# Sorted experts of the last layer: the first product with the weights as the stationary side, its result already transposed

## The chip, the cores and the metric

One core of a Trainium2 chip runs the whole program. The metric is device time in microseconds (us), the median of several executions. The core has a TensorE (PE: matmuls, and PEld: its weight loads), a VectorE (DVE), a ScalarE (ACT), a GpSimd (POOL) and a SyncE (SP, which here only issues transfers), and 16 DMA engines. The engines run side by side and meet at semaphores.

## The reference, cut to what matters

The program is a network of six blocks over 1024 tokens of width 512. The last block is a mixture of 8 experts with the best 2 taken for each token, plus a shared expert:

```python
def _moe_forward(x, router_w, w1, w2, shared_gate_up, shared_down, shared_gate_w):
    b, t, d = x.shape                       # 32, 32, 512
    xf = x.reshape(-1, d)                   # 1024 tokens
    probs = jax.nn.softmax(xf @ router_w, axis=-1)
    topw, topi = jax.lax.top_k(probs, K)    # K = 2 of E = 8
    combine = jnp.zeros((n, E)).at[jnp.arange(n)[:, None], topi].add(topw)
    h = jax.nn.silu(jnp.einsum('nd,edf->nef', xf, w1))     # w1: 8 x 512 x 512
    ye = jnp.einsum('nef,efd->ned', h, w2)                 # w2: 8 x 512 x 512
    routed = jnp.einsum('ne,ned->nd', combine, ye)
    gu = xf @ shared_gate_up
    ...
    return (routed + shared).reshape(b, t, d)
```

For one token and one chosen expert that is: y = silu(x w1) w2, all in float32.

## The kernel before, in words

The kernel computes the expert products only for the pairs of token and expert that the router chose. The 2048 pairs are sorted by expert into NT = 23 tiles of 128 rows; each tile belongs to one expert. GpSimd scatters the token rows into a DRAM array of tiles (`xs_dram`), SyncE loads tile after tile back, the results go tile by tile to `ys_dram`, and GpSimd gathers them from there at the end.

Every float32 product of this kernel is split: each operand is written as a high part rounded to F32R and a low part (the rest), and `split_product` (lines 758 to 760) issues three matmuls: high by high, high by low, low by high. `nc.tensor.matmul(out, a, b)` loads `a`, 128 x 128, as the stationary side and moves the columns of `b`. In the rows of the profile the moved tile stands first and the stationary one second, so `Wh,XTh` is weights moved over tokens held.

A weight matrix is a unit of 512 x 512, 1 MB. For the tiles there is a ring of four slots (`NW6`; two of them appear in the rows as `W`, `Wh`, `Wl`, two as `pool_area`, `W6h`, `W6l`). SyncE loads a unit (line 612) after DVE has split the one before it in the slot; ACT rounds it (`split_high`, line 1239), DVE takes the rest (`split_low`, line 1666). Each tile takes two units, w1 and w2 of its expert. Tile inputs have three buffers (`XS`, loaded by line 717).

For tile i the work is:

- xt: PE transposes the 128 x 512 tile in four 128 x 128 pieces into a PSUM bank (`transpose_rows`, line 1187); ACT writes the high part XTh (line 1514), DVE the low part XTl (line 1679).
- m1: `tile_product` (line 1190) with XTh, XTl held and w1 moved, 512 columns a matmul: 4 pieces of the inner dimension by 3, that is 12 matmuls into one bank, rows of the result on the partitions. ACT applies silu from PSUM into `HS` (line 1520).
- mt: PE transposes `HS`, again four pieces (line 1187); ACT writes HTh (line 1514), DVE HTl (line 1679).
- m2: `tile_product` with HTh, HTl held and w2 moved, 12 matmuls; ACT copies the result out (line 1528), SyncE stores it (line 722).

Each engine runs its program in the order written. In iteration i PE does m1(i), xt(i+1), m2(i-1), mt(i). ACT does silu(i), XTh(i+1), the high part of w1 of tile i+2, the copy of m2(i-1), HTh(i), the high part of w2 of tile i+1. DVE does XTl(i+1), the low part of that w1, HTl(i), the low part of that w2. SyncE issues in iteration i the tile i+2, then w1 of tile i+4 (when DVE has split w1 of tile i+2), the store of tile i-1, and w2 of tile i+3 (when DVE has split w2 of tile i+1). `plan()` (line 155) lists the PSUM banks in the order in which PE fills them, and which engine empties each; a bank is used again eight fills later.

Of the kernel before, what the change touches and what calls it, by code (L numbers as in the profile page):

```python
# [8 lines left out]
ACT = mybir.ActivationFunctionType  # L9
# [7 lines left out]
P = 128  # L17
D = 512
C = D // P
# [20 lines left out]
NT = (TOK * TOP + E * (P - 1)) // P  # L40
NW6 = 4
NXS, NHS, NYS = 3, 2, 3
# [112 lines left out]
def plan():  # L155
    J = Jobs()
# [132 lines left out]
    J.add(("xt", 0), "dve", split=True)  # L289
    for i in range(NT + 1):  # L290
        if i < NT:
            J.add(("m1", i), "act", unit=f"6.w1.{i}")
        if i + 1 < NT:
            J.add(("xt", i + 1), "dve", split=True)
        if i >= 1:
            J.add(("m2", i - 1), "act", unit=f"6.w2.{i - 1}")
        if i < NT:
            J.add(("mt", i), "dve", split=True)
    for t in range(T):
        J.add(("os", t), "dve", unit="5.down")  # L300
    return J
# [2 lines left out]
def build(nc, x, ctx, ctx_t, ctx_last, mask, units, vecs, rows, scalars, small, small2, jbd, con, dis, xs_dram, ys_dram, out):  # L304
    J = plan()

    with ExitStack() as stack:
# [23 lines left out]
        XTh = nc.alloc_sbuf_tensor_at("XTh", [P, 2, D], F32R, offset=tile_at(0))  # L331
        XTl = nc.alloc_sbuf_tensor_at("XTl", [P, 2, D], F32R, offset=tile_at(2))
        HTh = nc.alloc_sbuf_tensor_at("HTh", [P, 2, D], F32R, offset=tile_at(4))
        HTl = nc.alloc_sbuf_tensor_at("HTl", [P, 2, D], F32R, offset=tile_at(6))
# [49 lines left out]
        HS = A3t[:, NXS:NXS + NHS, :]  # L384
# [26 lines left out]
        ready = sem("ready")  # L411
        act_drained = sem("act_drained")
        dve_drained = sem("dve_drained")
# [18 lines left out]
        high = sem("high")  # L432
# [17 lines left out]
        act_step = sem("act_step")  # L450
# [45 lines left out]
                tmps[key] = len(tmps) + 1  # L496

        ring = [key for key in J.hi if key[0] == "h1"]
        silu_done = lambda i: J.drain["m1", i][1]
        y_copied = lambda i: J.drain["m2", i][1]  # L500

        def banks(key, n=1):
            b = J.bank[key]
            return PS[:, b, :] if n == 1 else PS[:, b:b + n, :]
# [241 lines left out]
        def _(pe):  # L746
# [83 lines left out]
            def wait(key):  # L830
                pe.wait_ge(*after(key))
# [3 lines left out]
            for g in range(G):  # L835
                for t in range(g * TG, g * TG + TG):
                    transpose_tile("t1", t, xn, XNB["t1"])
                w = wait_unit("0.wq")
# [5 lines left out]
            w = wait_unit("0.wk")  # L844
# [12 lines left out]
            for t in range(T + 1):  # L857
                if t < T:
                    wait(("qk", t // TG, C - 1))
                    wait_banks(("s", t))  # L860
                    for j in range(PB):
                        b = t * PB + j
                        pe.wait_ge(ctx_t_in[b % NCT], 16 * (b // NCT + 1))
                        for c in range(C):
                            mm = nc.tensor.matmul(banks(("s", t))[j * SEQ:(j + 1) * SEQ, 0:KEYS],  # L865
                                                  QK[:, c, b * SEQ:(b + 1) * SEQ], CT[b % NCT][:, c, 0:KEYS],
                                                  start=(c == 0), stop=(c == C - 1))
                        mm.then_inc(s_batch if j < PB - 1 else ready, 1)
                if t >= 1:
# [12 lines left out]
                    for j in range(PB):  # L882
                        b = v * PB + j
                        pe.wait_ge(ctx_in[b % NCK], 16 * (b // NCK + 1))
                        for k in range(KT):
                            mm = nc.tensor.matmul(bk[j * SEQ:(j + 1) * SEQ, :], PT1[:, v % 2, k * P + j * SEQ:k * P + (j + 1) * SEQ],  # L886
                                                  CK[b % NCK][:, k, :], start=(k == 0), stop=(k == KT - 1), skip_group_check=True)
# [8 lines left out]
            w = wait_unit("0.wv")  # L896
# [36 lines left out]
            for t in range(T):  # L933
                pe.wait_ge(qk_scaled, T + 1)
                wait_banks(("kq", t))
                for i in range(2):
                    mm = nc.tensor.transpose(banks(("kq", t))[0:R, i * P:(i + 1) * P], qk2[:, t, i * R:(i + 1) * R], ident)
# [6 lines left out]
            for t in range(T):  # L944
                wait(("A", t))
                wait_banks(("d", t))
                for c in range(C):
                    mm = nc.tensor.matmul(banks(("d", t))[:, c * P:(c + 1) * P], HH[:, t, c * P:(c + 1) * P], AT[:, t, :],
                                          start=True, stop=True)
                mm.then_inc(ready, 1)  # L950
            w = wait_unit("1.proj")
# [7 lines left out]
            for b in range(4):  # L959
                w = wait_unit(f"1.w1.{b}")  # L960
# [45 lines left out]
            w = wait_unit("2.k")  # L1006
            for g in range(G):
                feature_major(("k3",), w, T1, g)
            w = wait_unit("2.v")
# [16 lines left out]
            for b in range(4):  # L1026
                if b == 0:
                    per_token_rows("grow", T1, "wg")
                w = wait_unit(f"2.w1.{b}")
# [24 lines left out]
            for key, w in ((("kl",), wk), (("vl",), wv)):  # L1054
                wait_banks(key)
                for c in range(C):
                    mm = split_product(banks(key), cut(cl, slice(None), slice(c * BATCH, c * BATCH + P)),
                                       cut(w, slice(None), c, slice(None)), c == 0, c == C - 1)
# [3 lines left out]
            for m in range(C):  # L1062
                mm = nc.tensor.transpose(banks(("klt",))[:, m * BATCH:(m + 1) * BATCH], KLR[0:BATCH, m * P:(m + 1) * P], ident[0:BATCH, 0:BATCH])
# [9 lines left out]
            for b in range(BATCH + 1):  # L1073
                if b < BATCH:
# [4 lines left out]
                    for m in range(C):  # L1079
                        for c in range(C):  # L1080
                            mm = split_product(bk[:, m, :], cut(wk, slice(None), c, slice(m * P, (m + 1) * P)),
                                               cut(ct, slice(None), c, slice(None)), c == 0, c == C - 1)
                    mm.then_inc(ready, 1)
                    context_values(b, ct, 0)
                if b >= 1:
# [4 lines left out]
                    for k in range(KT):  # L1090
                        for hl in range(HG):
                            mm = nc.tensor.transpose(bk[:, k, hl * P:(hl + 1) * P], S4[v % 2][:, hl, k * P:(k + 1) * P], ident)  # L1092
# [3 lines left out]
                    for hl in range(HG):  # L1096
                        mm = nc.tensor.transpose(bk[0:1, hl * P:(hl + 1) * P], S4[v % 2][:, hl, KT * P:KEYS], ident)
# [35 lines left out]
            w = wait_unit("4.k")  # L1133
# [7 lines left out]
            w = wait_unit("4.v")  # L1141
# [19 lines left out]
            w = wait_unit("5.gate")  # L1161
# [21 lines left out]
            def transpose_rows(key, src):  # L1183

                wait_banks(key)
                for c in range(C):
                    mm = nc.tensor.transpose(banks(key)[:, c * P:(c + 1) * P], src[:, c * P:(c + 1) * P], ident)  # L1187
                mm.then_inc(ready, 1)

            def tile_product(key, unit, pair, i):  # L1190

                w = wait_unit(unit)
                wait_banks(key)
                for c in range(C):
                    mm = split_product(banks(key), cut(pair, slice(None), i % 2, slice(c * P, (c + 1) * P)),
                                       cut(w, slice(None), c, slice(None)), c == 0, c == C - 1)
                mm.then_inc(ready, 1)

            def transpose_in(i):
                pe.wait_ge(xs_in[i % NXS], 16 * (i // NXS + 1))  # L1200
                transpose_rows(("xt", i), XS[:, i % NXS, :])

            transpose_in(0)
            for i in range(NT + 1):
                if i < NT:
                    wait(("xt", i))
                    tile_product(("m1", i), f"6.w1.{i}", (XTh, XTl), i)
                if i + 1 < NT:
                    transpose_in(i + 1)
                if i >= 1:  # L1210
                    wait(("mt", i - 1))
                    tile_product(("m2", i - 1), f"6.w2.{i - 1}", (HTh, HTl), i - 1)
                if i < NT:
                    wait(("m1", i))
                    transpose_rows(("mt", i), HS[:, i % NHS, :])
            w = wait_unit("5.down")
            for t in range(T):
                wait(("su", t // TG, C - 1))
# [3 lines left out]
        def _(act):  # L1222
            own = [0]
# [288 lines left out]
            def high_tile(key, dst, i):  # L1512
                act.wait_ge(ready, J.ready[key])
                nc.scalar.copy(dst[:, i % 2, :], banks(key)).then_inc(high, 1)

            high_tile(("xt", 0), XTh, 0)
            for i in range(NT + 1):
                if i < NT:
                    act.wait_ge(ready, J.ready["m1", i])
                    nc.scalar.activation(HS[:, i % NHS, :], banks(("m1", i)), ACT.Silu).then_inc(act_drained, 1)  # L1520
                if i + 1 < NT:
                    high_tile(("xt", i + 1), XTh, i + 1)
                if i >= 1:
                    split_high(TILE0 + 2 * i + 3)
                    act.wait_ge(ready, J.ready["m2", i - 1])
                    if i - 1 >= NYS:
                        act.wait_ge(ys_out[(i - 1) % NYS], 16 * ((i - 1) // NYS))
                    nc.scalar.copy(YS[:, (i - 1) % NYS, :], banks(("m2", i - 1))).then_inc(act_drained, 1)
                if i < NT:
                    high_tile(("mt", i), HTh, i)  # L1530
                    split_high(TILE0 + 2 * i + 4)

        @block.gpsimd
# [53 lines left out]
        def _(dve):  # L1587
# [8 lines left out]
            def step(ins):  # L1596
                steps[0] += 1
                ins.then_inc(dve_step, 1)
# [72 lines left out]
            def low(key, pair, at, src=None, bias=None):  # L1671

                dve.wait_ge(high, J.hi[key])
                hi, lo = pair[0][at], pair[1][at]
                src = banks(key) if src is None else src
                if len(hi.shape) == 3:
                    src = src.rearrange("p (c n) -> p c n", c=C)
                if bias is None:
                    nc.vector.tensor_tensor(lo, src, hi.bitcast(F32), ALU.subtract).then_inc(dve_drained, 1)  # L1679
                else:  # L1680
                    nc.vector.scalar_tensor_tensor(lo, src, bias, hi.bitcast(F32), ALU.add, ALU.subtract).then_inc(dve_drained, 1)
# [426 lines left out]
            def low_tile(key, pair, i):  # L2108
                low(key, pair, (A_, i % 2, A_))

            low_tile(("xt", 0), (XTh, XTl), 0)
            for i in range(NT + 1):
                if i + 1 < NT:
                    low_tile(("xt", i + 1), (XTh, XTl), i + 1)
                if i >= 1:
                    split_low(TILE0 + 2 * i + 3)
                if i < NT:
                    low_tile(("mt", i), (HTh, HTl), i)
                    split_low(TILE0 + 2 * i + 4)
            for t in range(T):  # L2120
                for k in range(TOP):
# [65 lines left out]
```

## Time and profile before

| | |
|---|---|
| median of 3 runs | 1882.12 us (1880.67 to 1891.25) |
| the profiled execution | 1885.22 us, its span 1883.4 us |
| granted TensorE clock, mean over the span | 0.92 of full speed |
| PE busy | 1650.8 us, 88% |
| PE weight loads busy | 1337.6 us, 71% |
| DVE busy | 944.4 us, 50% |
| ACT busy | 646.0 us, 34% |
| DMA queue of SyncE | 160.62 MB, 24.5% of 16 engines' span |

A row of a group of instructions gives the line, the engine, what is written from what, the shape and the count; then the total busy time, the mean of one in ns, and the idle time before them with what ended it.
### The profile page before, as it was taken

The page shows a single profiled execution, that of the slowest core. Times are in us where ns is not written, and L with a number is a line of the kernel's source. Part 1 is how long each engine was busy: PE and PEld are TensorE (multiplying, and loading weights), DVE is VectorE, ACT ScalarE, POOL GpSimd, SP SyncE. Part 2 cuts the span into 40 slices and gives each one's busy share as a digit, 9 for nine tenths or more (in the row PEclk, how much of TensorE's full clock was granted, in tenths as well). Part 3 has the DMA queues.
Part 4 walks back from the last instruction along what each step waited for, and adds up shares of the span by engine and source line. Part 5 has one row for each costly group of instructions (what it writes and reads, how often), then busy time and mean ns, then how long its engine had stood idle before and what let it go on. Part 6 is the DMA issues. An engine that isn't in the chain of part 4 may idle for free.

```text
span 1883.4 us, 37877 instructions
## 1 busy us (share of the span) xinstructions
PE 1650.8 (88%) x16852; PEld 1337.6 (71%) x16852; DVE 944.4 (50%) x1370; ACT 646.0 (34%) x1138; POOL 143.2 (8%) x144
## 2 busy tenths in 40 slices
PE   4988789999965899998999999999799649878887
PEld 3734678887754788877888888888677547756665
DVE  5322774336135464563555555555551445566675
ACT  2211153334331412222443333333324112266661
POOL 1300610001000100030000000000030001300003
PEclk9989789999985999999999999999899658988899
DMA  5297001110110011111111111111201000488884
GB/s 200 79 363 294 1 23 51 45 61 35 45 47 4 23 45 45 45 53 50 58 57 53 52 52 52 52 35 35 74 18 54 4 5 1 149 305 309 316 299 151
DMA packets 60128, 171.41 MB, mean 91 GB/s; under 512 B 6432, under 2 KB 23328, under 8 KB 49600
## 3 DMA queue, kind: packets, MB, share of 16 engines
q1 hardware_dynamic: 57408, 160.62, 24.5%
q0 software_dynamic: 2560, 8.39, 1.4%
q8 instruction: 133, 2.18, 0.5%
q14 instruction: 27, 0.22, 0.0%
HBM read 150.57 MB, written 18.35 MB: 90 GB/s over the span
## 4 chain that ended last, share of the span: by engine, by line
PE 74%; DVE 8%; issue 8%; DMA 5%; ACT 3%; POOL 2%; SPq 0%; DVEq 0%; POOLq 0%; ACTq 0%
PE PS L758 20%; PE PS L759 19%; PE PS L760 19%; DMA pool_area<-xs_dram 3%; PE PS L986 2%; PE PS L1123 2%; PE PS L1092 2%; PE PS L865 1%; PE PS L1125 1%; PE PS L886 1%; PE PS L1000 1%; PE PS L1107 1%; DVE bns L1601 1%; PE PS L1187 1%; PE PS L773 1%
## 5 line engine op out<-in xcount | busy, mean ns | idle before, releaser
L758 PE MATMUL PS<-T1h,Wh 128*128 128x512 f32 x512 | 205.5, 401 | 17.0 <-DVE T1l L1679 11.9
L759 PE MATMUL PS<-T1l,Wh 128*128 128x512 f32 x512 | 203.3, 397 | 0.0
L760 PE MATMUL PS<-T1h,Wl 128*128 128x512 f32 x512 | 203.1, 397 | 0.0
L1666 DVE TENSOR_TENSOR Wl<-W,Wh 128x2048 fp32r<-128x2048 f32 x58 | 132.8, 2291 | 126.6 <-ACT Wh L1239 126.6
L1239 ACT CAST Wh<-W 128x2048 fp32r<-128x2048 f32 x58 | 110.6, 1908 | 144.0 <-PE PS L760 132.1
L1539 POOL TENSOR_TENSOR rs<-ve,half 128x1 f32<-128x1 f32 (+1 forms) x64 | 50.2, 784 | 1427.9 <-DVE ve L1616 1096.5
L758 PE MATMUL PS<-CTh,Wh 128*128 128x256 f32 x512 | 148.1, 289 | 0.6 <-ACT SCP L1427 0.6
L759 PE MATMUL PS<-CTl,Wh 128*128 128x256 f32 x512 | 144.6, 282 | 0.0
L760 PE MATMUL PS<-CTh,Wl 128*128 128x256 f32 x512 | 144.5, 282 | 0.0
L2002 DVE COPY pool_area<-PS 128x512 f32<-128x512 f32 x64 | 44.3, 692 | 165.7 <-PE PS L760 165.7
L758 PEld LDWEIGHTS PS<-T1h,Wh 128*128 128x128 f32 x512 | 99.0, 193 | 39.2 <-DVE T1l L1679 13.0
L758 PE MATMUL PS<-Wh,B1h 128*128 128x512 f32 x320 | 126.6, 396 | 0.0
L760 PE MATMUL PS<-Wh,B1l 128*128 128x512 f32 x320 | 124.7, 390 | 0.0
L759 PE MATMUL PS<-Wl,B1h 128*128 128x512 f32 x320 | 124.6, 389 | 0.0
L760 PEld LDWEIGHTS PS<-T1h,Wl 128*128 128x128 f32 x512 | 98.6, 193 | 21.3
L759 PEld LDWEIGHTS PS<-T1l,Wh 128*128 128x128 f32 x512 | 99.0, 193 | 20.5
L758 PE MATMUL PS<-Wh,CTh 128*128 128x512 f32 x256 | 103.4, 404 | 0.0
L760 PE MATMUL PS<-Wh,CTl 128*128 128x512 f32 x256 | 100.2, 391 | 0.0
L759 PE MATMUL PS<-Wl,CTh 128*128 128x512 f32 x256 | 100.1, 391 | 0.0
L758 PEld LDWEIGHTS PS<-CTh,Wh 128*128 128x128 f32 x512 | 97.7, 191 | 2.3 <-issue 1.0
L759 PEld LDWEIGHTS PS<-CTl,Wh 128*128 128x128 f32 x512 | 98.0, 191 | 0.0
L760 PEld LDWEIGHTS PS<-CTh,Wl 128*128 128x128 f32 x512 | 97.9, 191 | 0.0
(316 smaller groups left out, 3408.6 us busy)
## 6 DMA issues: line engine op xcount, KB each, us to landing
W<-units_dram SPq DMA_DIRECT2D x58, 1024.0 KB, 5.2
pool_area<-units_dram SPq DMA_DIRECT2D x23, 1024.0 KB, 5.6
pool_area<-ctx_t_dram SPq DMA_DIRECT2D x32, 512.0 KB, 4.1
T1f<-ctx_dram SPq DMA_DIRECT2D x25, 512.0 KB, 7.0
H<-ctx_t_dram SPq DMA_DIRECT2D x15, 516.0 KB, 7.9
T1f<-ctx_t_dram SPq DMA_DIRECT2D x12, 516.0 KB, 7.6
xs_dram<-pool_area SPq DMA_DIRECT2D x23, 256.0 KB, 2.5
pool_area<-xs_dram SPq DMA_DIRECT2D x23, 256.0 KB, 5.6
```

What stands on the lines that cost most here:

```text
L758: nc.tensor.matmul(out_, a[0], b[0], start=first, stop=False)
L759: nc.tensor.matmul(out_, a[0], b[1], start=False, stop=False)
L760: return nc.tensor.matmul(out_, a[1], b[0], start=False, stop=last)
L773: mm = nc.tensor.transpose(o_[:, c * P:(c + 1) * P], src(t)[:, c * P:(c + 1) * P], ident)
L865: mm = nc.tensor.matmul(banks(("s", t))[j * SEQ:(j + 1) * SEQ, 0:KEYS], QK[:, c, b * SEQ:(b + 1) * SEQ], CT[b % NCT][:, c, 0:KEYS], start= ...
L986: mm = nc.tensor.matmul(bk[js, hl, hb * SEQ:(hb + 1) * SEQ], a[hs, hb, ts], k[hs, hb, ts], start=(i == 0), stop=(i == len(pairs) - 1))
L1092: mm = nc.tensor.transpose(bk[:, k, hl * P:(hl + 1) * P], S4[v % 2][:, hl, k * P:(k + 1) * P], ident)
L1123: nc.tensor.matmul(out_, Vb[v % 2][:, k, hs], PT4[v % 2][:, k, ps], start=(k == 0), stop=False)
L1239: nc.scalar.copy(high_w(u), raw(u)).then_inc(w_high, 1)
L1539: nc.gpsimd.tensor_tensor(rs[:, t, 0:n], ve[:, t, 0:n], half[:, 0:n], ALU.pow).then_inc(power_ready, 1)
L1666: nc.vector.tensor_tensor(low_w(u), raw(u), high_w(u).bitcast(F32), ALU.subtract).then_inc(w_split, 1)
L2002: nc.vector.tensor_copy(Vb[b % 2][:, k, :], banks(("v4", b, k))).then_inc(dve_drained, 1)
```

## The change

The first expert product of each tile is turned round. In the new `hidden_product` w1 is the stationary side, cut into 16 pieces of 128 x 128 (4 pieces m of the hidden dimension by 4 pieces c of the inner one), and the 128 token columns of XTh, XTl are moved. There are 16 x 3 = 48 matmuls of 128 columns, and the hidden tile comes out transposed: hidden features on the partitions, four quarters of one bank. silu is applied to this tile, ACT then rounds it from `HS` in SBUF to HTh and waits for its own silu first; DVE takes the low part from `HS`. The four transposes mt and their bank are gone, 23 tiles long. The bank of m1 is now released by DVE's low part and not by silu. ACT writes HTh(i) straight behind silu(i), ahead of XTh(i+1); DVE writes HTl(i) ahead of XTl(i+1). m2(i-1) waits for what was mt(i-1) and now is m1(i-1), both of them the drain by DVE. SyncE's and GpSimd's programs stay as they are.

```diff
@@ plan()
-            J.add(("m1", i), "act", unit=f"6.w1.{i}")
+            J.add(("m1", i), "dve", unit=f"6.w1.{i}", split=True)
         if i + 1 < NT:
             J.add(("xt", i + 1), "dve", split=True)
         if i >= 1:
             J.add(("m2", i - 1), "act", unit=f"6.w2.{i - 1}")
-        if i < NT:
-            J.add(("mt", i), "dve", split=True)
@@ block.tensor
+            def hidden_product(i):
+
+                key = ("m1", i)
+                w = wait_unit(f"6.w1.{i}")
+                wait_banks(key)
+                for m in range(C):
+                    for c in range(C):
+                        mm = split_product(banks(key)[:, m * P:(m + 1) * P], cut(w, slice(None), c, slice(m * P, (m + 1) * P)),
+                                           cut((XTh, XTl), slice(None), i % 2, slice(c * P, (c + 1) * P)), c == 0, c == C - 1)
+                mm.then_inc(ready, 1)
...
                     wait(("xt", i))
-                    tile_product(("m1", i), f"6.w1.{i}", (XTh, XTl), i)
+                    hidden_product(i)
                 if i + 1 < NT:
                     transpose_in(i + 1)
                 if i >= 1:
-                    wait(("mt", i - 1))
+                    wait(("m1", i - 1))
                     tile_product(("m2", i - 1), f"6.w2.{i - 1}", (HTh, HTl), i - 1)
-                if i < NT:
-                    wait(("m1", i))
-                    transpose_rows(("mt", i), HS[:, i % NHS, :])
@@ block.scalar
                     act.wait_ge(ready, J.ready["m1", i])
-                    nc.scalar.activation(HS[:, i % NHS, :], banks(("m1", i)), ACT.Silu).then_inc(act_drained, 1)
+                    if i >= NHS:
+                        act.wait_ge(dve_drained, J.drain["m1", i - NHS][1])
+                    step(nc.scalar.activation(HS[:, i % NHS, :], banks(("m1", i)), ACT.Silu))
+                    act.wait_ge(act_step, own[0])
+                    nc.scalar.copy(HTh[:, i % 2, :], HS[:, i % NHS, :]).then_inc(high, 1)
...
-                    high_tile(("mt", i), HTh, i)
                     split_high(TILE0 + 2 * i + 4)
@@ block.vector
             for i in range(NT + 1):
+                if i < NT:
+                    low(("m1", i), (HTh, HTl), (A_, i % 2, A_), HS[:, i % NHS, :])
                 if i + 1 < NT:
                     low_tile(("xt", i + 1), (XTh, XTl), i + 1)
                 if i >= 1:
                     split_low(TILE0 + 2 * i + 3)
                 if i < NT:
-                    low_tile(("mt", i), (HTh, HTl), i)
                     split_low(TILE0 + 2 * i + 4)
```

## Rows read from the trace of the kernel before

**Rows 1.** The page: busy times, and the chain that ended last, by engine.
```profile
PE 1650.8 (88%) x16852; PEld 1337.6 (71%) x16852; DVE 944.4 (50%) x1370; ACT 646.0 (34%) x1138; POOL 143.2 (8%) x144
PE 74%; DVE 8%; issue 8%; DMA 5%; ACT 3%; POOL 2%; SPq 0%; DVEq 0%; POOLq 0%; ACTq 0%
```
**Rows 2.** Timeline, PE, first and last tiles: start us, length us, engine, line.
```profile
1656.83 0.80 PE L758 MATMUL PS<-Wh,XTh 128*128 128x512 f32 x1 [2.52 <-DVE XTl L1679]
1661.03 0.60 PE L1187 MATMUL PS<-cst,pool_area 128*128 128x128 f32 x4
...
1847.80 0.50 PE L758 MATMUL PS<-Wh,HTh 128*128 128x512 f32 x1 [1.45 <-DVE HTl L1679]
```
**Rows 3.** Timeline, PE, one period of two tiles.
```profile
1768.36 0.66 PE L1187 MATMUL PS<-cst,pool_area 128*128 128x128 f32 x4 [2.29 <-DMA pool_area<-xs_dram]
1768.77 0.63 PE L758 MATMUL PS<-W6h,HTh 128*128 128x512 f32 x1
...
1772.50 0.39 PE L758 MATMUL PS<-W6h,HTh 128*128 128x512 f32 x1
...
1773.20 0.60 PE L1187 MATMUL PS<-cst,pool_area 128*128 128x128 f32 x4
1773.55 0.48 PE L758 MATMUL PS<-W6h,XTh 128*128 128x512 f32 x1
...
1776.41 0.60 PE L1187 MATMUL PS<-cst,pool_area 128*128 128x128 f32 x4
...
1785.32 0.66 PE L1187 MATMUL PS<-cst,pool_area 128*128 128x128 f32 x4 [2.32 <-DMA pool_area<-xs_dram]
```
**Rows 4.** Two stretches of 17 us: length, busy PE PEld DVE ACT POOL, PEclk, DMA share, GB/s.
```profile
1758.00:1775.00 17.00, 14.71 (x66) 11.70 (x65) 11.82 (x9) 11.70 (x13) 0.00 (x0) 0.90 0.88 308
1775.00:1792.00 17.00, 14.68 (x66) 11.67 (x65) 11.81 (x9) 11.69 (x13) 0.00 (x0) 0.90 0.86 310
```
**Rows 5.** Who waited for whom, 1656 to 1850 us: us in total, times, longest.
```profile
PE PS L1187 <- DMA pool_area<-xs_dram: 25.7, 11, 3.5
```
**Rows 6.** Timeline, SyncE's issues of a weight unit and of a tile behind it.
```profile
1779.69 0.35 SPq L612 DMA_DIRECT2D pool_area<-units_dram  x1
1780.09 1.07 SPq L717 DMA_DIRECT2D pool_area<-xs_dram  x1
```
**Rows 7.** Groups of instructions by line, 1656 to 1851 us.
```profile
L1666 DVE TENSOR_TENSOR Wl<-W,Wh 128x2048 fp32r<-128x2048 f32 x22 | 50.4, 2292 | 16.6 <-ACT Wh L1239 16.6
L1239 ACT CAST Wh<-W 128x2048 fp32r<-128x2048 f32 x22 | 42.1, 1914 | 0.0
L1679 DVE TENSOR_TENSOR HTl<-PS,HTh 128x512 fp32r<-128x512 f32 x23 | 15.8, 688 | 8.0 <-ACT HTh L1514 8.0
L1520 ACT ACTIVATE pool_area<-PS 128x512 f32<-128x512 f32 x23 | 13.8, 599 | 13.1 <-PE PS L760 13.1
L1514 ACT CAST HTh<-PS 128x512 fp32r<-128x512 f32 x23 | 13.6, 592 | 0.3 <-PE PS L1187 0.3
```
**Rows 8.** Timeline, PE: F32R products with 256 columns moved, first and last of 39.
```profile
999.83 0.28 PE L758 MATMUL PS<-CTh,Wh 128*128 128x256 f32 x1
...
1004.39 0.28 PE L760 MATMUL PS<-CTh,Wl 128*128 128x256 f32 x1
```
**Rows 9.** Timeline, weight loads: two F32R loads behind the transposes of xt.
```profile
1756.59 0.19 PEld L758 LDWEIGHTS PS<-W6h,XTh 128*128 128x128 f32 x1
1756.70 0.19 PEld L759 LDWEIGHTS PS<-W6l,XTh 128*128 128x128 f32 x1
```
**Rows 10.** Timeline, weight loads of unsplit float32 products with 8 columns moved.
```profile
1618.31 1.87 PEld L1177 LDWEIGHTS PS<-tiny,jb 128*128 128x128 f32 x16
```
**Rows 11.** Unsplit float32 with 512 columns moved, 8 records, four products.
```profile
1442.65 3.60 PE L1140 MATMUL PS<-pool_area,jb 128*128 128x512 f32 x8
```
**Rows 12.** Timeline, weight loads of unsplit float32 products at the granted clock 0.5.
```profile
239.21 3.11 PEld L948 LDWEIGHTS PS<-pool_area 128*128 128x128 f32 x14
```
**Rows 13.** DMA of the stretch 1660 to 1850 us: volume, and issues of tiles.
```profile
DMA packets 11925, 53.83 MB, mean 283 GB/s; under 512 B 1328, under 2 KB 1328, under 8 KB 6704
pool_area<-xs_dram SPq DMA_DIRECT2D x20, 256.0 KB, 5.6
```

More of the change, by code:

```diff
@@ L498, in build @@
         ring = [key for key in J.hi if key[0] == "h1"]
-        silu_done = lambda i: J.drain["m1", i][1]
         y_copied = lambda i: J.drain["m2", i][1]
```

## The prediction

> **What bounds the kernel now.** I read the page first. The chain that ended last is 74% PE, and PE is busy 88% of the span, so work added to PE is work on the path, unless PE waits for something else in that place [rows 1]. The next step is to find the stretch that the change touches: from the first m1 start at 1656.83 us to the last m2 start at 1847.80 [rows 2]. With the last product (2.86 us, below) it ends at 1850.66, so the stretch is 193.8 us for 23 tiles. Nothing outside it is changed.
>
> Inside it the timeline of PE repeats every two tiles: 1768.36 to 1785.32 is 16.96 us, 8.48 us a tile [rows 3]. Read by distances of starts at full clock, a product of 12 matmuls takes 1773.55 to 1776.41 = 2.86 us, four transposes 1776.41 to the next product 0.35 us. A tile has two of each, 6.42 us, a pair of tiles 12.84. The other 4.1 us are two things. PE idles before the first transposes, 2.3 us as the row gives it (2.5 from where the last product's columns end), and behind this pause the granted clock is 0.5: the ten matmuls from 1768.77 to 1772.50 take 3.73 us where 2.28 would do, 1.45 more. The rest, some 0.15 us, is the slower transposes in the same place. The stretches of 17 us show a clock of 0.90 throughout [rows 4]. The idle time is a wait for the tile's transfer, 25.7 us in 11 waits [rows 5]: SyncE issues the tile behind a 1 MB weight unit at 1780.09 and PE starts on it at 1785.32 [rows 6]. The DMA engines are 0.86 to 0.88 busy at 308 to 310 GB/s [rows 4]. A tile moves 2 x 1 MB and 2 x 256 KB = 2.62 MB, so even at a share of 1.0 (350 GB/s, worked out as 308/0.88) it needs 7.5 us. So this stage is bound by the weights' transfers and their ring, and PE has 2 us of slack a tile. PE's slack is what the change spends. ACT (two casts of 1.91, three or four steps of 0.6) and DVE (2 x 2.29 + 2 x 0.69 = 5.96 us) stay below both [rows 7].
>
> **What the change removes.** mt goes: four transposes and the step to the next product, 0.35 us of PE a tile [rows 3]. No new tile of work appears on ACT or DVE: silu, the cast to HTh and the low part keep their shapes, only read from `HS` instead of PSUM; I price that at nothing, since ACT and DVE each have over 2 us free a tile.
>
> **What it adds.** m1 has 48 matmuls of 128 columns instead of 12 of 512. The moved columns are the same, 6144, but each matmul now has its own load of 128 x 128 weights. No row shows F32R with 128 columns moved, so its start distance is bounded:
>
> - From below: F32R with 512 columns takes 0.228 us (2.86 us for 12, less about 0.13 for the step from the transposes), with 256 columns (1004.39 - 999.83)/38 = 0.120 [rows 3, 8]. The difference of 256 columns is 0.107 us; carried on to 128 columns it is 0.067. That holds only if the weight load is no limit.
> - The weight load: behind the transposes, where the array has nothing else to do, two F32R loads start at 1756.59 and 1756.70, 0.11 us apart [rows 9]. In the stream with 8 columns moved only loads can set the pace: 16 in 1.87 us, (1.87 - 0.19)/15 = 0.112 us [rows 10]. At 256 columns the load is just hidden behind 0.120; at 128 it is not.
> - From above: an unsplit float32 product of 512 columns runs as two records, (3.60 - 0.60)/7 = 0.429 us each, 0.86 us a product, four times F32R [rows 11]. If F32R with few columns moved is no faster than that, 128 columns cost 4 x 0.053 to 2 x 0.112 = 0.21 to 0.224 us.
>
> I take 0.112, the measured pace of loads that nothing hides; the nearest row of F32R itself gives 0.120 and is the upper end of the likeliest case.
>
> The Trainium skill (TensorE: Matmul & The Clock Gate, LDWEIGHTS) has a load take its column count over 1.2 GHz, 107 ns for 128 columns, whatever is moved. That rule speaks against this change, and the 0.112 of the trace agrees with it.
>
> So m1 = 48 x 0.112 + 0.13 = 5.5 us, and a tile on PE is 5.5 (m1) + 0.35 (xt) + 2.86 (m2) = 8.71 us at full clock. This is above the 7.5 us of the transfers and 0.23 above today's 8.48. With 0.120 it is 9.1.
>
> **Who is late next.** With PE at 8.71 the bound moves to PE, if nothing else waits. The tile's transfer: SyncE's issue of tile i+3 follows DVE's split of w2 of tile i+1. In iteration i DVE ends that split about 14.3 us after m1(i) starts (m1 ends at 5.5; silu, HTh, XTh, cast by 9.5; copy of m2 and the second cast by 12.0; split by 14.3), and xt(i+3) comes at 22.9, 8 us later, where the median landing is 5.6 us [rows 13]. So the wait of 25.7 us disappears, and with it the pauses behind which the clock falls. XTl(i+1): silu, HTh and XTh end about 2.1 us after m1, XTl about 2.9 after; m2(i-1) ends 3.2 after. It is hidden by 0.3 us, and this is the thinnest cover in the plan: HTh now stands ahead of XTh on ACT, and its wait for its own silu, some 0.1 us, holds back XTh, the cast of w1 and all of DVE behind it. If the cover fails, PE waits some 0.3 us a tile, 7 us in all. The bank of m1 is released later, but comes round after eight fills, more than two tiles; nothing. m2(i-1) waits for a drain finished 6 us before; nothing. At the end the last m2 waits for silu, HTh, HTl (2.2 us) beside m2(21) (2.86), so 1847.80's idle time of 1.45 us [rows 2] goes too.
>
> **The sum.** m1(0) and xt(1): 5.5 + 0.35, plus 1.34 for the low clock at the start, as it costs today (4.20 us from 1656.83 to 1661.03 against 2.86 [rows 2]). Then 22 periods of 8.71 = 191.6, less one xt, plus the last m2 of 2.86: 201.3 us against 193.8, +7.5 us. With 0.120: 210, +16. The profiled execution has 1885.22 us, 1.8 us more than its span, and lies 3.1 above the median; added to the median of 1882.12 the likeliest time is 1889.6 us, its own range 1884 to 1902.
>
> **The rivals.**
>
> 1. *F32R with 128 columns runs at a quarter of the rate.* For: no row has F32R under 256 columns, and the kernel's other split products keep 256 or more. Against: from 512 to 256 columns the cost only halves, with no step, and unsplit float32 is shown as two records for a product, a form that F32R does not have. Price: 48 x 0.224 + 0.13 = 10.9 us for m1, 14.1 a tile; 10.9 + 0.35 + 1.34 + 22 x 14.1 - 0.35 + 2.86 = 325 us, +131: 2013 us.
>
> 2. *The clock falls in the new stream.* Half of its time no columns move. The products of rows 12 are a stream without pauses at 0.5, and their loads are (3.11 - 0.33)/13 = 0.214 us apart [rows 12]. Against: these follow a stretch in which PE mostly idled. Price if only m1 is at 0.5: 10.4 us, 13.6 a tile, +120 us: 2002. With m2 at 0.5 as well it would be some 2060.
>
> 3. *The loads are hidden after all, and the kernel gets faster.* At 0.067 us m1 is 3.3 us, a tile on PE 6.5, as today. Then the ring bounds. HTh no longer waits for PE's transposes, nor the second split for HTh behind them, so w2's load and the tile behind it are issued earlier, and the stage could come down to the 7.5 us of full transfers: 23 x 7.5 = 172 us against 193.8, -21: 1861 us. It decides only if the distance is under about 0.08 (48 x 0.08 + 0.13 + 3.21 = 7.2). Against: rows 9 and 10, both 0.11.
>
> The Trainium skill (TensorE: Matmul & The Clock Gate, Back-to-back issue gap) gives 81 ns for pairs of load and matmul at 128 columns, which would make the third rival's case: 3.9 us for m1, and a stage at the transfers' pace. The trace's 0.112 for float32 data stands against it.
>
> 4. *The added PE time is hidden.* If some waits for tiles stay while the casts come earlier, PE's 0.23 us a tile is lost in them, and the time is within 3 us of 1882.
>
> **Chances.** Likeliest case 0.52, of it 0.27 within 0.5% and 0.25 slower (0.5% is 9.4 us, about what a measurement tells from no change; the sum stands at 7.5, and 0.120 or a missing cover crosses the bound). Quarter rate 0.24, low clock 0.06, hidden loads 0.10, nothing 0.08. Faster 0.10, same 0.35, slower 0.55. The range of 1874 to 2016 leaves out most of the third rival and half of the second.
>
> **What would show it.** The start distance of two m1 matmuls decides between the cases: 0.112 to 0.120, 0.067, or over 0.21 at full clock. Right: a pair of tiles in 17.4 to 18.2 us, no wait of xt for the tile's transfer, granted clock 1.0 through the stage, DMA share near 0.85, no wait of m1 for XTl. Wrong: waits for xs_dram still there, or a clock of 0.5 with PE never idle.

## The result, and the profile after

The changed kernel is slower: 1898.95 us (median of 15 runs, 1893.74 to 1907.59) against 1884.81 us (15 runs, 1878.49 to 1891.25), ratio 1.0076, 95% interval 1.0060 to 1.0092, or 14 us. The forecast was 1889.6 us, 7.5 us over the kernel before, with 1884 to 1902 as the likeliest case's own range and 1874 to 2016 as the whole range. The profiled execution of after is the longest of its 15: 1907.59 us, span 1905.8. It is read for its stages, not for its total.

The page, busy times and chain by engine, in the form of [rows 1]:

```profile
PE 1697.3 (89%) x17588; PEld 1405.3 (74%) x17588; DVE 944.2 (50%) x1370; ACT 645.7 (34%) x1138; POOL 142.9 (7%) x144
PE 77%; DVE 8%; issue 8%; ACT 3%; DMA 2%; POOL 2%; SPq 0%; POOLq 0%; DVEq 0%; ACTq 0%
```

DVE and ACT have the same work as before. PE has 736 matmuls more: 23 x (36 - 4). DMA's share of the chain fell from 5% to 2%.

PE's timeline in the middle of the stage, start, length, engine, line; this answers to [rows 3]:

```profile
1742.86 0.22 PE L755 MATMUL PS<-XTh,W6h 128*128 128x128 f32 x1
1742.91 0.28 PE L756 MATMUL PS<-XTl,W6h 128*128 128x128 f32 x1
1743.03 0.27 PE L757 MATMUL PS<-XTh,W6l 128*128 128x128 f32 x1
1743.14 0.27 PE L755 MATMUL PS<-XTh,W6h 128*128 128x128 f32 x1
...
1748.16 0.62 PE L1184 MATMUL PS<-cst,pool_area 128*128 128x128 f32 x4
1748.54 0.48 PE L755 MATMUL PS<-Wh,HTh 128*128 128x512 f32 x1
...
1751.36 0.22 PE L755 MATMUL PS<-XTh,Wh 128*128 128x128 f32 x1
```

The tokens now stand first, as the moved side. The starts are 0.11 us apart. m1 is 1742.86 to 1748.16 = 5.30 us, xt 0.38, m2 2.82 (1748.54 to 1751.36), a tile 8.50 us with no idle time. Before, a tile took 8.48 [rows 3]. So in the steady tiles the two kernels are level, and the 14 us are elsewhere.

The weight loads of the same place have the same pace:

```profile
1742.97 0.19 PEld L757 LDWEIGHTS PS<-XTh,W6l 128*128 128x128 f32 x1
1743.08 0.19 PEld L755 LDWEIGHTS PS<-XTh,W6h 128*128 128x128 f32 x1
```

Now the first tiles of after, the same view. The row at 1656.04 is xt(0), then come m1(0) at 1659.96, xt(1) at 1670.26, m1(1) at 1673.13, xt(2) at 1683.43, m2(0) at 1684.16 and m1(2) at 1688.16:

```profile
1656.04 1.12 PE L1184 MATMUL PS<-cst,pool_area 128*128 128x128 f32 x4 [10.89 <-DMA pool_area<-xs_dram]
1659.96 0.48 PE L755 MATMUL PS<-XTh,Wh 128*128 128x128 f32 x1 [2.80 <-DVE XTl L1687]
1660.23 0.42 PE L756 MATMUL PS<-XTl,Wh 128*128 128x128 f32 x1
...
1670.26 1.07 PE L1184 MATMUL PS<-cst,pool_area 128*128 128x128 f32 x4
1673.13 0.48 PE L755 MATMUL PS<-XTh,Wh 128*128 128x128 f32 x1 [1.79 <-DVE XTl L1687]
...
1683.43 1.07 PE L1184 MATMUL PS<-cst,pool_area 128*128 128x128 f32 x4
1684.16 0.78 PE L755 MATMUL PS<-W6h,HTh 128*128 128x512 f32 x1
...
1686.78 0.40 PE L755 MATMUL PS<-W6h,HTh 128*128 128x512 f32 x1
...
1688.16 0.22 PE L755 MATMUL PS<-XTh,W6h 128*128 128x128 f32 x1
```

And stretches of 17 us (length, busy PE PEld DVE ACT POOL, granted clock, DMA share, GB/s), which answer to [rows 4]:

```profile
1658.00:1675.00 17.00, 13.25 (x61) 12.85 (x61) 4.13 (x5) 4.58 (x5) 0.00 (x0) 0.50 0.55 226
1675.00:1692.00 17.00, 17.00 (x92) 16.21 (x92) 6.15 (x5) 5.89 (x6) 0.00 (x0) 0.66 0.30 86
...
1743.00:1760.00 17.00, 17.00 (x131) 16.04 (x130) 11.73 (x8) 11.58 (x13) 0.00 (x0) 1.00 0.85 313
```

m1(0) and m1(1) ran at 0.5 (1.2 GHz), starts 0.215 us apart, 10.3 us each, with PE busy throughout. The clock came to 1.0 (2.4 GHz) only in m2(0), whose first matmuls are 0.43 and whose last are 0.23 us apart. In the kernel before, the clock came up inside m1(0), some 2.8 us after its first matmul of 512 columns, and m1(0) took 4.20 us [rows 2].

The stage, first m1 start to end of the last m2 (1872.81 here), is 212.9 us against 193.8. Adding it up: 5.30 + 0.38 + 22 x 8.50 - 0.38 + 2.82 = 195.1 at full clock without waits; m1(0) and m1(1) at the low clock 10.0 more; m1(1) waiting for XTl 2.5 (1670.26 to 1673.13, where 0.38 is normal); xt(2) and m2(0) at the low clock 1.5; late tiles 3.7, nearly all of it one wait at 1719.6 us and the low clock behind it. That makes 212.8. The list of waits shows what is left of the 25.7 us of [rows 5]: 1.8 us in two waits. The 10.9 us in it is the wait for the first tile, which [rows 5] left out by its window:

```profile
PE PS L1184 <- DMA pool_area<-xs_dram: 12.7, 3, 10.9
```
```profile
1721.18 1.11 PE L1184 MATMUL PS<-cst,pool_area 128*128 128x128 f32 x4 [1.54 <-DMA pool_area<-xs_dram]
```

The late tile belongs to the execution more than to the kernel: the traces of after_burst and after_wide3 below, which load their tiles in the same way, have no wait for a tile behind the first one. Without it the stage is 209.2 us, 15.4 more than before, and the medians differ by 14.

The stage is 19.1 us longer in these two executions. Nearly all of the rest of the 22.4 us between the spans lies in front of it, where nothing was changed (the first m1 starts at 1659.96 against 1656.83).

### The profile page after: what moved, and what is told of

Same layout as the page of the kernel before. It is cut to its first block, busy times and chain, and to the rows that moved or that the text cites. A ratio compares the mean times of both kernels' runs of the same rounds, so it can differ in the third digit from the quotient of the medians.

```text
span 1905.8 us, 39347 instructions
## 1 busy us (share of the span) xinstructions
PE 1697.3 (89%) x17588; PEld 1405.3 (74%) x17588; DVE 944.2 (50%) x1370; ACT 645.7 (34%) x1138; POOL 142.9 (7%) x144
## 4 chain that ended last, share of the span: by engine, by line
PE 77%; DVE 8%; issue 8%; ACT 3%; DMA 2%; POOL 2%; SPq 0%; POOLq 0%; DVEq 0%; ACTq 0%
PE PS L755 21%; PE PS L756 20%; PE PS L757 20%; PE PS L983 2%; PE PS L1120 2%; PE PS L1089 2%; PE PS L862 1%; PE PS L1122 1%; PE PS L883 1%; PE PS L997 1%; PE PS L1104 1%; DVE bns L1609 1%; DVE Wl L1674 1%; ACT SCP L1274 1%; PE PS L770 1%
```

## The experiments

Two theories on the 14 us. **A**: they are lost at the start, because the clock is down when the tiles begin and the new stream of 128 columns doesn't bring it up. **B**: they are spread over the tiles. A second question is what covered PE's added work, which is 2.07 us a tile (8.50 - 6.43) and not the 0.02 that the periods show. The fillers in the first three groups of runs are matmuls whose results are overwritten; they are put where PE would wait, to see what the clock does.

### Fillers in two pauses

```diff
+            def filler(key, n):
+                wait_banks(key)
+                for k in range(n):
+                    nc.tensor.matmul(banks(key)[:, 0:512], B1h[:, k % C, 0:P], B1h[:, k % C, 0:512], start=True, stop=True)
...
+            filler(("xt", 0), 46)
             transpose_in(0)
+            filler(("m1", 0), 11)
```

> The changed kernel with filler products in PE's pause before the first tile: 46 F32R matmuls of 512 columns before xt(0), 11 more between xt(0) and m1(0). Their results are overwritten. In the changed kernel m1(0) and m1(1) run at the granted clock 0.5 (starts 0.215 us apart, 10.1 us each) and the tiles behind m2(0) at 0.111 (5.2 us). Theory A (the loss is at the start: the clock is down when the tiles begin and the new stream doesn't bring it up): with the fillers m1(0) and m1(1) take 5.3 us each, the stage is 9 to 11 us shorter, about 1888 us, within 3 us of the kernel before. Theory B (the loss is spread over the tiles, by the added matmuls): the steady period stays 8.50 us and the time stays at 1897 to 1899.

Measured: 1897.86 us (1894.13 to 1900.39, 6 runs), ratio to the kernel before 1.0063 (1.0039 to 1.0086). The time is the one that theory B gave; the timeline says that it is so for another reason:

```profile
1665.52 0.62 PE L1184 MATMUL PS<-cst,pool_area 128*128 128x128 f32 x4
1668.35 0.33 PE L755 MATMUL PS<-XTh,Wh 128*128 128x128 f32 x1 [2.20 <-DVE XTl L1696]
```

m1(0) now took 5.4 us at the clock 1.0. Behind it came the pause before m1(1), in which XTl(1) is made. The first matmuls of m1(1) still ran at the full clock, 0.11 us apart; it fell 1 us after m1(1) had begun:

```profile
1669.18 0.27 PE L756 MATMUL PS<-XTl,Wh 128*128 128x128 f32 x1
1669.29 0.37 PE L757 MATMUL PS<-XTh,Wl 128*128 128x128 f32 x1
...
1669.67 0.41 PE L756 MATMUL PS<-XTl,Wh 128*128 128x128 f32 x1
1669.88 0.41 PE L757 MATMUL PS<-XTh,Wl 128*128 128x128 f32 x1
```

Its windows:

```profile
1664.00:1671.00 7.00, 4.80 (x37) 4.56 (x35) 3.01 (x3) 3.50 (x4) 0.00 (x0) 0.88 0.56 234
1671.00:1678.00 7.00, 7.00 (x34) 7.00 (x34) 0.58 (x1) 0.00 (x0) 0.00 (x0) 0.50 0.55 187
```

In the second PE is busy for all 7 us, and the clock stays at 0.5. What this run can't tell is whether the pause or the new stream let the clock fall.

The kernel before with the same fillers:

> The kernel before with the same fillers of 512 columns. Theory A: the old m1(0) lost only 1.3 us at the low clock, so this is 1 to 3 us faster than before, about 1881 to 1883 us; the distance between the two kernels with fillers is what the steady tiles differ by, 0 to 5 us. Theory B: the distance between the two kernels with fillers is still 14 us.

Measured: 1885.86 us (1881.86 to 1891.68, 12 runs), ratio 1.0004 (0.9988 to 1.0020). The forecast of theory A, 1 to 3 us faster, is missed by the median, though the interval (-2 to +4 us) doesn't exclude it. The distance between the two kernels with fillers is 12 us, near the 14 of theory B and not the 0 to 5 of theory A; m1(1) and m2(0) of after_wide were slow again in its trace, which is 6 us of it. The fillers did act here. m1(0) ran at full clock and took 2.86 us (1654.87 to 1657.73) instead of 4.20; but the waits for late tiles, 25.7 us in [rows 5], came to more:

```profile
PE PS L1187 <- DMA pool_area<-xs_dram: 27.5, 13, 4.2
```

In a stage that waits for its transfers the gain at the start was lost again.

### Fillers in three pauses, and in two without the long one

```diff
+                    if i == 1:
+                        filler(("m1", 1), 12)
                     wait(("xt", i))
                     hidden_product(i)
```

> after_wide with 12 more fillers of 512 columns in the third pause, between xt(1) and m1(1), where the clock fell in after_wide (0.5 from 1669.3 us, with m1(1) at 0.196 us a start). Theory A (the clock is down when the first products begin, and it comes up only in products of 512 columns): now both m1(0) and m1(1) run at 0.111, 9 to 11 us less than the changed kernel, about 1888 to 1890 us. If it is not the pause that lets the clock fall but the new stream itself, it falls again in m1(0) or m1(1), and the time stays at 1895 to 1899.

Measured: 1890.34 us (1884.37 to 1896.72, 12 runs), ratio 1.0029 (1.0012 to 1.0045): 5.6 us over the kernel before in the same comparison, where the changed kernel was 14 over it. The 12 runs lie in two groups, six at 1884.4 to 1888.6 us and six at 1892.1 to 1896.7; only one of the first was profiled, so what the others lost is not known. In the profiled execution the clock is 1.0 in all windows:

```profile
1657.00:1664.00 7.00, 7.00 (x55) 6.63 (x55) 1.13 (x2) 2.38 (x4) 0.00 (x0) 1.00 0.65 270
1664.00:1671.00 7.00, 7.00 (x59) 6.79 (x58) 2.46 (x2) 2.00 (x3) 0.00 (x0) 1.00 0.24 69
```

Then only 9 fillers behind xt(0) and 9 behind xt(1); the 11 us before xt(0) stay empty:

> The changed kernel with fillers of 512 columns only behind xt(0) and behind xt(1), 9 each; the 11 us before xt(0) stay empty, so the clock is at 0.5 when they begin. At 0.5 nine of them take 3.8 us against a pause of 3.2. If a few products of 512 columns bring the clock up, as twelve did in the kernel before (1656.8 to 1659.7 us), m1(0) or at the latest m1(1) runs at 0.111: 4 to 9 us less than the changed kernel, 1889 to 1894 us. If not, m1(0) and m1(1) stay at 0.215 and the time at 1898 to 1900.

Measured: 1887.87 us (1883.50 to 1892.83, 12 runs), ratio 1.0026 (1.0012 to 1.0040). Nine matmuls of 512 columns in a pause that is there anyway bring the clock up: the windows go from 0.56 to 1.0, and m1(0) starts at the full clock at 1656.44 us.

```profile
1650.00:1657.00 7.00, 5.13 (x19) 4.34 (x20) 5.13 (x3) 3.73 (x3) 0.00 (x0) 0.56 1.03 424
1657.00:1664.00 7.00, 7.00 (x56) 6.69 (x56) 0.77 (x2) 2.02 (x4) 0.00 (x0) 1.00 0.69 288
```

So theory A holds. Each kernel is compared with runs of the kernel before that were taken beside it: 14.1 us over it without the fillers, 3.8 us over it with them (1887.87 against 1884.11). Some 10 of the 14 us go with the low clock at the start, and about 4 remain; the two intervals don't overlap. In its trace the stage is 198.2 us against 193.8.

### Is it the kind of stream, or only the pauses?

The same two and three pauses, filled with F32R matmuls of 128 columns, each with its own weight load.

> As after_wide, but the pause is filled with 94 and 22 F32R matmuls of 128 columns, each with its own weight load, about as long (0.111 us each at full clock). Theory A1 (what keeps the clock up is columns moved, and half of the new stream's time moves none): the clock falls as without fillers, m1(0) and m1(1) take 10.1 us each, the time stays at 1897 to 1900 us or gets longer by the fillers at the low clock (116 x 0.215 = 25 us against a pause of 14: up to 1910). Theory A2 (only idle time of PE counts, any stream would do): as after_wide, about 1888 us.

Measured: 1902.52 us (1897.87 to 1910.80, 6 runs), ratio 1.0098 (1.0070 to 1.0126). The clock held at 1.0 through ten microseconds of the narrow fillers. It fell 2.2 us after m1(0) had begun, with 0.9 us of idle time ahead of m1(0) that the fillers didn't cover, and stayed down through the rest of m1(0) and m1(1):

```profile
1640.00:1650.00 10.00, 10.00 (x91) 10.00 (x90) 7.62 (x6) 6.36 (x5) 1.62 (x2) 1.00 0.88 304
1650.00:1657.00 7.00, 5.56 (x49) 5.28 (x48) 3.85 (x3) 3.44 (x3) 0.00 (x0) 0.99 1.02 389
1657.00:1664.00 7.00, 6.99 (x33) 6.59 (x32) 0.00 (x0) 0.81 (x2) 0.00 (x0) 0.50 0.69 289
```

> The changed kernel with fillers in the same three pauses as after_wide3, but F32R matmuls of 128 columns with a load each (94, 24, 24 of them, 0.111 us apart at full clock). Theory A1 (with the pauses closed it is the kind of stream that decides: half of its time no columns move, and a run of narrow matmuls alone lets the clock fall): the clock falls before or in m1(1), m1(0) and m1(1) take up to 10.1 us each, 1897 to 1905 us. Theory A2 (pauses alone decide): clock 1.0 throughout as in after_wide3, 1888 to 1892 us.

Measured: 1902.56 us (median of 9 runs), ratio 1.0087 (1.0065 to 1.0109); they lie in two groups: three executions at 1887.8 to 1890.9 us with mean clocks of 0.932 to 0.936, six at 1902.4 to 1905.4 with 0.923 to 0.929. The profiled one is of the first group and has 1.0 throughout the start. That the slow group lost the clock is read from its times and mean clocks alone; none of it was profiled. The ratio is above that of after_wide3, and the intervals don't overlap, so with the same pauses filled the kind of stream makes a difference; but as one execution kept the clock at 1.0 through narrow fillers, m1(0) and m1(1), the narrow stream does not always lose it. Neither A1 nor A2 is right as I wrote it: pauses and the kind of stream both count.

That a low clock did not come back in the narrow F32R stream is seen in every trace in which m1(0) or m1(1) ran at it: twice each in the changed kernel, in after_narrow and in after_deep (below), once in after_wide, for 6 to 10 us each time. It is not so for every narrow stream. In the kernel before, a stream of unsplit float32 matmuls with 128 columns moved and a load each (line 948, the one of [rows 12]) began at 238.62 us at the clock 0.5, behind other narrow float32 matmuls from 231.40 us on, and the clock came up in it, some 4.5 us after its start (windows of 1 us):

```profile
242.00:243.00 1.00, 1.00 (x6) 1.00 (x6) 1.00 (x1) 1.00 (x4) 0.00 (x0) 0.50 0.00 0
243.00:244.00 1.00, 1.00 (x10) 1.00 (x9) 1.00 (x2) 0.97 (x4) 0.00 (x0) 0.91 0.00 0
```

What exactly decides stays open.

### What covered the added work

```diff
-NXS, NHS, NYS = 3, 2, 3
+NXS, NHS, NYS = 5, 2, 3
...
-        HS = A3t[:, NXS:NXS + NHS, :]
-        YS = A3t[:, NXS + NHS:NXS + NHS + NYS, :]
+        HS = XN
+        YS = A3t[:, NXS:NXS + NYS, :]
```

> The kernel before with five buffers for tile inputs instead of three (silu's output moves to a free tile), so that SyncE issues each tile two tiles earlier. Nothing else. If the stage before was bound by the tile's transfer arriving late behind the weights (the wait of 2.3 us a pair and the low clock behind it), both go: a tile comes down from 8.48 towards the 7.5 us of full transfers, 10 to 21 us faster. If it was bound by the total rate of the transfers, the wait moves to the weights and the time stays within 4 us.

Measured: 1844.49 us (1842.67 to 1847.60, 6 runs), ratio 0.9785 (0.9761 to 0.9808): 41 us faster, twice the most that I had thought possible. A window and one tile of this kernel:

```profile
1717.00:1734.00 17.00, 17.00 (x85) 13.98 (x84) 15.28 (x11) 15.48 (x16) 0.00 (x0) 1.00 1.01 407
```
```profile
1722.22 0.48 PE L758 MATMUL PS<-W6h,XTh 128*128 128x512 f32 x1
...
1725.08 0.60 PE L1187 MATMUL PS<-cst,pool_area 128*128 128x128 f32 x4
1725.43 0.48 PE L758 MATMUL PS<-Wh,HTh 128*128 128x512 f32 x1
...
1728.65 0.49 PE L758 MATMUL PS<-Wh,XTh 128*128 128x512 f32 x1
```

m1, xt, m2 and the transposes mt from 1722.22 to 1728.65 are 6.43 us a tile. In this stretch PE never waits, the clock is 1.0 and the transfers run at 407 GB/s. The stage before was not bound by the transfers' rate, but by a tile being issued too late.

The changed kernel with the same edit:

> The changed kernel with five buffers for tile inputs instead of three, the same edit that took the kernel before from 1885 to 1844 us (a tile from 8.48 to 6.43 us, PE never waiting). Theory C (the added PE time of 2.07 us a tile is real, and in the comparison of the two kernels it was covered by the wait for the tile): PE already never waits in the changed kernel, so nothing is gained but the one late tile at 1719 us: a tile stays at 8.50 us, 1893 to 1899 us, 2.5 to 3% slower than the kernel before with the same edit. Theory D (the new stream shares the old bound): it gains as the kernel before did, to about 1855 us.

Measured: 1899.21 us (1895.77 to 1900.32, 6 runs), ratio to the kernel before 1.0074 (1.0058 to 1.0090). Nothing gained: theory D falls, and C holds, at the upper edge of its 1893 to 1899. With the tiles on time in both, the change costs 1899.2 - 1844.5 = 54.7 us (3.0%). In the two traces the stage is 209.0 us against 154.9, 54.1 more. Of this 23 x 2.07 = 48 is the added work at full clock, some 10 is lost in the first three tiles, where m1(0) and m1(1) again have starts 0.215 us apart, and some 3 is given back in the last tiles, where only the old form has small waits (1.45 us of them for HTl).

### Loads or columns?

```diff
+        nc.tensor.matmul(o_[:, m, :]..., w[0][:, c, at], XTb[:, i % 2::2, cs_], ...)      # high | low tokens, 256 columns
+        nc.tensor.matmul(o_[:, m, 0:P], w[1][:, c, at], XTh[:, i % 2, cs_], ...)          # 128 columns
```

> after_deep with XTh and XTl moved together, 256 columns, over each piece of high weights: 16 matmuls of 256 and 16 of 128 columns, 32 weight loads instead of 48, the same 6144 columns. The result leaves out the term of high weights by low tokens (its columns are moved, its half of the banks is not read). If loads set the pace: 16 x 0.120 + 16 x 0.111 = 3.7 us for m1 instead of 5.3, a tile in 6.9 us instead of 8.50, 23 x 1.6 = 37 us off after_deep. If columns moved set the pace, m1 stays at 5.3 us and so does the time.

Measured: 1854.36 us (1853.37 to 1854.49, 4 runs), 44.9 us under after_deep. A product of 256 and one of 128 columns take 0.23 us together:

```profile
1680.00 0.34 PE L1205 MATMUL PS<-XTb,Wh 128*128 128x256 f32 x1
1680.17 0.22 PE L1207 MATMUL PS<-XTb,Wl 128*128 128x128 f32 x1
1680.23 0.33 PE L1205 MATMUL PS<-XTb,Wh 128*128 128x256 f32 x1
```

m1 is 16 x 0.233 = 3.7 us with the same 6144 columns, and a tile takes 6.83 us. A third fewer loads take 1.6 us off m1, so the columns moved don't set the pace. The total fell by 45 us and not by the 37 forecast: here the clock came up inside m1(0), 6.4 us after its start, and the first three tiles are 11.5 us shorter, of which the fewer loads explain 5. A tile still isn't under the 6.43 us of the old form.

In all these kernels each matmul has a load of its own, so "loads" means pairs of a load and a matmul. That 0.111 us isn't a cost of every pair is seen in the kernel before, at the clock 1.0: 16 matmuls of 32 columns moved, with loads of 128 x 32, start 0.009 us apart.

```profile
890.53 0.33 PE L1123 MATMUL PS<-pool_area 128*32 128x32 f32 x16
```

No run changes the size of a load in m1 alone.

### The fastest version

> The kernel before with five tile buffers and the fillers (46, 11, and 3 before m1(1)). before_deep has m1(0) at the clock 0.5 (4.9 us instead of 2.6) and is otherwise bound by PE at 6.43 us a tile. Expected 1 to 3 us under before_deep, about 1842 us; 0 if the fillers delay the first tile as much as they save.

Measured: 1840.12 us (1835.13 to 1843.06, 5 runs), ratio 0.9762 (0.9741 to 0.9782). Five tile buffers, the old orientation, and the clock kept up into the first product: 45 us under the kernel before, 59 under the changed one. The fillers' part is 4 us between two medians that were measured on different chips, and the two ratios' intervals overlap (0.9761 to 0.9808 without them), so it is not shown. Its trace has m1(0) at full clock, 2.86 us where before_deep takes 5.28.

## Why the prediction was right, and where it was not

- **The price of a matmul of 128 columns** was taken at 0.112 us, the pace of weight loads that nothing hides. Measured 0.111. The bounds of 0.067 and 0.224 and with them the first and third rivals fell. That the columns moved don't set it is shown by after_pair_deep.
- **A tile on PE**, 8.71 us, was 8.50. In m1 the 0.13 us for the step from the transposes isn't there, since m1 now follows m2 and not a transpose, and 48 starts at slightly under 0.112 give the rest. Over 23 tiles this is 5 us to the good.
- **PE becomes the bound and the wait for the tile's transfer goes**: right. There is no wait in the steady part and the clock is 1.0; late tiles are left in some executions only. XTl's cover of 0.3 us held in every steady tile.
- **The low clock at the start** is the term of the sum that was mis-sized. I wrote "plus 1.34 for the low clock at the start, as it costs today". It measured 11.5 us: both first products at 0.5 and the beginning of m2(0). The old 1.34 belonged to a stream of 512 columns, in which the clock came up. The second rival had the right element, the clock in the new stream, in the wrong place: it doesn't fall in the steady tiles, where each m1 is followed by 2.8 us of 512 columns, but it didn't rise in the first two, where there is no m2 between. That the m2 between is the reason is likely and not shown by a run of its own. The rival rested on [rows 12], and I read only the first 14 loads of that stream; further on its clock came up, as shown above.
- **The first m1(1)** stands 2.87 us behind xt(1), 2.5 us more than the sum has. I had found this chain (silu, HTh, then XTh) and hidden it behind m2(i-1); ahead of m1(1) there is no m2, so nothing hides it. In the kernel before, the same place took 2.04 us (1661.03 to 1663.07), with mt(0) in it.
- **What bounds the stage before** was wrong in one step: "even at a share of 1.0 (350 GB/s, worked out as 308/0.88) it needs 7.5 us". before_deep moves 407 GB/s, 6.4 us a tile, at a share that the profile gives as 1.01. The share isn't in proportion to the rate: 0.88 at 308 and 1.01 at 407. So the change spent not 2 us of slack behind a hard limit, but time that another edit could have had. The forecast of this kernel's time did not hang on it, since PE was over either figure.

Against the profiled execution the errors add up so: 201.3 us forecast, 4.8 less for the tiles, 10.2 more for the clock, 2.5 for XTl, 3.7 for the late tiles, 212.9. The mechanism of the steady tiles was right. That the total lay inside the range of the likeliest case is partly luck. Its upper end of 1902 came from a price of 0.120 a matmul that did not occur, and the real excess came from the first two tiles; 14 us is nearly twice the 7.5 of the sum.

## What to carry to other kernels

With 128 x 128 F32R weights held, a matmul costs at full clock 0.228 us at 512 columns moved, 0.120 at 256 and 0.111 at 128: from 512 to 256 half the cost goes, from 256 to 128 almost nothing. Count loads as well as columns before turning a product round to save a transpose. A stage that is level in its period may have spent slack that was only a late issue: take the wait away in both versions (here two more input buffers) before calling the work free. When a change alters the first products behind a pause, price them at the low clock, and don't take over the time in which the old products came out of it.

## What the runs showed of the hardware that was not expected

- The F32R stream of 128 columns moved and a load each, with PE 100% busy in the profile, ran twice 10.3 us at 1.2 GHz without the clock rising, with a pause of 2.9 us between (after, after_deep). The same kind of stream kept a high clock for 10 us (after_narrow).
- In m2(0) behind it, matmuls of 512 columns had the clock at 2.4 GHz after 2.1 to 4.2 us (after_deep 2.1, after 2.5, after_narrow 3.8, after_wide 4.2). In before_deep all twelve matmuls of m1(0), 5.3 us, ran at 1.2 GHz, and the clock came up only behind them:

```profile
1661.76 0.63 PE L760 MATMUL PS<-Wh,XTl 128*128 128x512 f32 x1
1662.18 0.73 PE L1187 MATMUL PS<-cst,pool_area 128*128 128x128 f32 x4
```

- At the low clock the narrow starts are 0.215 us apart, at the high one 0.111: the load's pace goes with TensorE's clock.
- The DMA engines moved 407 GB/s for weights and tiles together, while a share of 0.88 was shown at 308.
